# Keys and queries made feature-major ahead of a delta-rule recurrence, and two steps of its order moved

## The chip, the cores and the metric

The kernel runs on one core of one Trainium2 chip. The metric is the device time in microseconds (us) of one execution. A core has a matmul engine (PE, with its weight loads PEld), a vector engine (DVE), a scalar engine (ACT), a general engine (POOL), a queue engine (SP) from which every transfer of this kernel is issued, and 16 DMA engines.

## The reference

Input is x of 8 batches by 512 tokens by 128 features. After a layer norm it is projected to 8 heads of queries, keys and values of 64 features, and to a decay and a beta for 8 modes of each head. A key or a query is rotated (a rotary embedding whose frequencies differ by head and mode) and normalised, and each mode keeps a 64 by 64 state:

```
S = S * exp(g);  kv = k^T S;  S = S + k (v - kv) beta;  o = q^T S        (once per token)
rotary(x) = [x1*cos + x2*sin, -x1*sin + x2*cos]                          (x1, x2: halves of 64 features)
```

The outputs of the modes are mixed with softmax weights, gated and projected. A second layer norm and 8 experts, of which 2 are chosen per token, follow. Everything is float32.

## The kernel before, in words

The program has five stages with a full barrier between them: `prepare` (small constants), `project`, `tables` (sines and cosines), `recurrence`, `experts`.

**project** goes over 8 batches of 4 tiles of 128 tokens. PE forms queries, keys, values and gates of a tile; ACT copies them out of PSUM and squares queries and keys; DVE sums the squares and, one batch later, writes normalised keys and queries into `win` (L470), POOL their negated first halves (L508), so that a row of `win` is 96 wide: 64 features and the negated half once more. SP stores `win` as token rows (`KQ_s`, L246), values (`V_s`) and decays (`G_s`, `EG_s`).

**tables** makes, head by head, a cosine and a sine plane for all modes (ACT, L590 and L593) and stores both (L554) together with the columns of decays (`COL_s`, one transfer of 3 MB).

**recurrence** goes over 64 sequences n (a head and a batch). Tokens stand in chunks of 64 (8 chunks c), and each chunk is two blocks of 32 tokens. The loop runs over steps k and is a software pipeline over four sequences: in step k the recurrence of sequence k is solved, scores of a = k+1 are formed, keys and queries of b = k+2 are rotated, and those of t = k+3 are turned from token rows to feature rows. The turn is a matmul of `win` against the identity (PE, L1021, four groups of 8 matmuls) followed by a copy from PSUM (ACT, L787) into `kqT`; its four planes are the keys, the keys with their halves exchanged and signed, and the same of the queries.

In a step each engine runs a fixed list. DVE takes 8 score chunks out of PSUM with their decay factors (`take`, L885), among them rotates keys and queries by tables (L902, L903, L909), transposes the blocks to lanes (L915), runs 30 pairs of an elimination (L922, L923) and transposes back (L933 into `TM`, L934 into `XO`). PE forms the scores (L1059, L1063; three PSUM banks `SP` in rotation, so that score 3 needs the bank of take 0), the merges of the two blocks' inverses (L1043 first, L1045 second part; they need `TM` and `XO`), and then chunk by chunk values, reads, outputs and the state (L1097, L1106, L1132, L1120, L1111). ACT makes the decay factors (`exp`, L795), copies merges (L778, L780), residuals (L808), decayed states (L815), weighted keys (L802), W (L863), S (L868) and the outputs O (L876, once per step, the last thing in it).

The order inside a step is written by hand: `PE_PLACES` and `ACT_PLACES` say which piece of the sequences ahead is issued at which of 16 places among the 8 chunks ("score 6" is a score chunk of a, "next 0" one of b, "keys 2" the keys by token, "turn 1" a turn). No planner or scheduler is in play; engines wait on semaphores alone. SP also has a fixed list, so that a transfer that waits holds those behind it.

Of the kernel before, what the change touches and what calls it, by code (L numbers as in the profile page):

```python
# [37 lines left out]
WIN = DK * 3 // 2  # L38
# [38 lines left out]
def program(nc, x, Wq, Wk, Wv, Wbeta, Wtg, mode_logits, log_decay, omega_log, Wg, Wo, gate_w, w13, w2,  # L77
# [5 lines left out]

    KQ_s = dram("KQ_s", (H, B, 128, NT, 2 * WIN))
    V_s = dram("V_s", (H, B, SPAN, SUPER, DV))
    G_s = dram("G_s", (H, B, 2, M, T))
    EG_s = dram("EG_s", (H, B, M, T))
    COL_s = dram("COL_s", (H, B, 128, 3, PAIRS, SUPER))
    TAB_s = dram("TAB_s", (H, 2, 2, HALF, PAIRS, T))
# [95 lines left out]
def project(nc, sems, fresh, x, wq, wk, wv, wbt, rho, tri, ones_c, ident, XN_s, raw, KQ_s, V_s, G_s, EG_s):  # L185

    with ExitStack() as ctx:
# [3 lines left out]
        def ps(name, shape):  # L191
# [9 lines left out]
        ssq, less = sb("ssq", [128, 2, 2, NT, H]), sb("less", [128, 2, 2, NT, H])  # L201
        win = sb("win", [128, NT, H, 2 * WIN])
# [4 lines left out]
        QB, KB = [ps(f"q{i}", [128, 512]) for i in range(2)], [ps(f"k{i}", [128, 512]) for i in range(2)]  # L207
        VB, ZB = ps("v", [128, 512]), ps("z", [128, NT, 2 * HM])
        GB, TB = ps("g", [128, 2, NT, HM]), ps("t", [128, 512])

        (l_x0, l_x1, l_x2, dve_s, xn_done, xt_done, xt_copied, pe_q, pe_k, pe_z, pe_v, freed_q, k_copied, freed_k, freed_v,
         summed, std_in, std_out, ss_in, ss_out, logs_in, logs_out, decay_in, g_done, sums, gt_done, raw_s, exp_in, exp_out,
         lowered, flipped, q_done, halves, put_x0, put_x1, put_v0, put_v1, put_g, put_k) = sems[:39]
        l_x, put_x, put_v = (l_x0, l_x1, l_x2), (put_x0, put_x1), (put_v0, put_v1)

        def in_order(begin, tile, after, end):

            begin(0)
            for b in range(B + 1):
                for i in range(NT):  # L220
                    if b < B:
                        tile(b, i)
                    if b:
                        after(b - 1, i)
                if b < B:
                    end(b)
                    if b + 1 < B:
                        begin(b + 1)

        with nc.Block() as block:  # L230
            @block.sync
            def _(sp):
                def load(b):
                    sp.dma_start(xs[:, b % 3], x[b].rearrange("(i p) d -> p i d", p=128)).then_inc(l_x[b % 3], 16)

                def late(b):

                    sp.wait_ge(gt_done, 3 * (b + 1))
                    for h in range(H):
                        for u, rows in enumerate((gt, gt2)):  # L240
                            sp.dma_start(G_s[h, b, u], rows[M * h:M * h + M, :]).then_inc(put_g, 16)
                        sp.dma_start(EG_s[h, b], egt[M * h:M * h + M, :]).then_inc(put_g, 16)
                    sp.wait_ge(q_done, b + 1)
                    sp.wait_ge(halves, 2 * NT * (b + 1))
                    for i in range(NT):
                        sp.dma_start(KQ_s[:, b, :, i, :].rearrange("h p e -> p h e"), win[:, i, :, :]).then_inc(put_k, 16)  # L246

                for b in range(3):
                    load(b)
                for b in range(B):  # L250
                    sp.wait_ge(xt_copied, b + 1)
                    sp.dma_start(XN_s[b], xT[:, b % 2]).then_inc(put_x[b % 2], 16)
                    if b + 3 < B:
                        sp.wait_ge(xt_done, b + 1)
                        load(b + 3)
                    if b:
                        late(b - 1)
                    sp.wait_ge(freed_v, NT * (b + 1))
                    for i in range(NT):
                        for c2 in range(2):  # L260
                            sp.dma_start(V_s[:, b, :, 2 * i + c2, :].rearrange("h t e -> t h e"),
                                         vv[64 * c2:64 * c2 + 64, b % 2, i, :, :]).then_inc(put_v[b % 2], 16)
                late(B - 1)
                for u in range(2):
                    sp.wait_ge(put_x[u], 16 * (B // 2))
                    sp.wait_ge(put_v[u], 16 * 2 * NT * (B // 2))
                sp.wait_ge(put_g, 16 * 3 * H * B)
                sp.wait_ge(put_k, 16 * NT * B)

            @block.tensor  # L270
            def _(pe):
# [9 lines left out]
                def tile(b, i):  # L281

                    n = NT * b + i
                    lhsT = xT[:, b % 2, 128 * i:128 * i + 128]
                    if i == 0:
                        pe.wait_ge(xt_copied, b + 1)
                    if n >= 2:
                        pe.wait_ge(freed_q, 2 * (n - 1))
                    pe.matmul(QB[n % 2][:, :], lhsT, wq[:, :], start=True, stop=True).then_inc(pe_q, 1)
                    if n >= 2:  # L290
                        pe.wait_ge(freed_k, n - 1)
                    pe.matmul(KB[n % 2][:, :], lhsT, wk[:, :], start=True, stop=True).then_inc(pe_k, 1)
# [3 lines left out]
                    if n:  # L296
                        pe.wait_ge(freed_v, n)
                    pe.matmul(VB[:, :], lhsT, wv[:, :], start=True, stop=True).then_inc(pe_v, 1)
# [16 lines left out]
                in_order(begin, tile, after, lambda b: None)  # L315

            @block.scalar
            def _(act):
# [11 lines left out]
                def tile(b, i):  # L330

                    n = NT * b + i
                    act.wait_ge(pe_q, n + 1)
                    if i == 0 and b >= 2:
                        act.wait_ge(q_done, b - 1)
                        act.wait_ge(halves, 2 * NT * (b - 1))
                    act.copy(qk[:, b % 2, 0, i, :], QB[n % 2][:, :]).then_inc(freed_q, 1)
                    if n >= 2:
                        act.wait_ge(summed, 2 * (n - 2) + 1)
                    act.activation(sqq[:, n % 2, 0, :], QB[n % 2][:, :], ACT.Square).then_inc(freed_q, 1)  # L340
                    act.wait_ge(pe_k, n + 1)
                    act.copy(qk[:, b % 2, 1, i, :], KB[n % 2][:, :]).then_inc(k_copied, 1)
                    if n >= 2:
                        act.wait_ge(summed, 2 * (n - 2) + 2)
                    act.activation(sqq[:, n % 2, 1, :], KB[n % 2][:, :], ACT.Square).then_inc(freed_k, 1)
                    act.wait_ge(pe_v, n + 1)
                    if i == 0 and b >= 2:
                        act.wait_ge(put_v[b % 2], 16 * 2 * NT * (b // 2))
                    act.copy(vv[:, b % 2, i, :, :], VB[:, :].rearrange("p (h d) -> p h d", h=H)).then_inc(freed_v, 1)

                def after(b, i):
# [7 lines left out]
                    elif i == 2:  # L359
                        act.wait_ge(sums, b + 1)  # L360
                        if b:
                            act.wait_ge(put_g, 16 * 3 * H * b)
# [12 lines left out]

                def end(b):
# [9 lines left out]
                in_order(begin, tile, after, end)  # L386

            @block.vector
            def _(dve):
# [28 lines left out]
                def tile(b, i):  # L418

                    n = NT * b + i  # L420
                    dve.wait_ge(freed_q, 2 * n + 2)
                    dve.tensor_reduce(ssq[:, b % 2, 0, i, :], sqq[:, n % 2, 0, :].rearrange("p (h d) -> p h d", h=H), AX_X, ALU.add).then_inc(summed, 1)
                    dve.wait_ge(freed_k, n + 1)
                    dve.tensor_reduce(ssq[:, b % 2, 1, i, :], sqq[:, n % 2, 1, :].rearrange("p (h d) -> p h d", h=H), AX_X, ALU.add).then_inc(summed, 1)
# [19 lines left out]
                def after(b, i):  # L444

                    if i == 0:
# [5 lines left out]
                        if b >= 2:  # L452
                            dve.wait_ge(halves, 2 * NT * (b - 1))
                        dve.tensor_scalar(less[:, b % 2], ssq[:, b % 2], -1.0, None, ALU.mult).then_inc(flipped, 1)
# [7 lines left out]
                    elif i in (1, 2):  # L462
                        query = i == 2
                        if i == 1:
                            dve.wait_ge(k_copied, NT * (b + 1))
                            if b:
                                dve.wait_ge(put_k, 16 * NT * b)
                        at = WIN if query else 0
                        for t in range(NT):
                            last = dve.tensor_tensor(win[:, t, :, at:at + DK],  # L470
                                                     qk[:, b % 2, 0 if query else 1, t, :].rearrange("p (h d) -> p h d", h=H),
                                                     bcast(ssq[:, b % 2, 0 if query else 1, t, :], 2, DK), ALU.mult)
                        if query:
                            last.then_inc(q_done, 1)
                        else:
                            v(last)
# [13 lines left out]
                in_order(begin, tile, after, end)  # L490

            @block.gpsimd
            def _(pool):
                def after(b, i):

                    if i not in (1, 2):
                        return
                    query = i == 2
                    at = WIN + DK if query else DK
                    if i == 1:  # L500
                        pool.wait_ge(flipped, b + 1)
                        pool.wait_ge(k_copied, NT * (b + 1))
                        if b:
# [1081 lines left out]
```

## Time and profile before

| what | value |
|---|---|
| median of 3 runs | 4353.59 us (4347.05 to 4381.92) |
| profiled execution, span | 4385.0 us, 0.7% over the median |
| PE busy | 3813.9 us, 87% |
| DVE busy | 3552.6 us, 81% |
| ACT busy | 2905.5 us, 66% |
| POOL busy | 380.0 us, 9% |
| stages | prepare and project 0 to 275, tables to 351, recurrence to 3910, experts to 4385 |

Busy shares are means over the stages. The recurrence is 81% of the span, and there the two engines with the highest share are PE and DVE. One step of it can be measured from one copy of O to the next.

### The profile page before, as it was taken

The page shows a single profiled execution, that of the slowest core. Times are in us where ns is not written, and L with a number is a line of the kernel's source. Part 1 is how long each engine was busy: PE and PEld are TensorE (multiplying, and loading weights), DVE is VectorE, ACT ScalarE, POOL GpSimd, SP SyncE. Part 2 cuts the span into 40 slices and gives each one's busy share as a digit, 9 for nine tenths or more (in the row PEclk, how much of TensorE's full clock was granted, in tenths as well). Part 3 has the DMA queues.
Part 4 walks back from the last instruction along what each step waited for, and adds up shares of the span by engine and source line. Part 5 has one row for each costly group of instructions (what it writes and reads, how often), then busy time and mean ns, then how long its engine had stood idle before and what let it go on. Part 6 is the DMA issues. An engine that isn't in the chain of part 4 may idle for free. (4 is left out here: it accounts for less than half of the span.)

```text
span 4385.0 us, 193447 instructions
## 1 busy us (share of the span) xinstructions
PE 3813.9 (87%) x85713; PEld 3121.1 (71%) x85713; DVE 3552.6 (81%) x6909; ACT 2905.5 (66%) x9768; POOL 380.0 (9%) x220
## 2 busy tenths in 40 slices
PE   5513898999999999998999899999998999979999
PEld 2203787788778878777877778777777787766666
DVE  5676898888889988888898889889898988835665
ACT  5743677777677777777776767777677777744443
POOL 1230010000001000000000001000000000000000
PEclk8756899999899999999999989999999999989999
DMA  4664122222222222222221222232222222121110
GB/s 115 166 173 118 49 57 76 57 57 62 70 57 57 69 69 60 62 53 68 57 66 48 75 57 57 59 77 65 53 58 68 66 56 61 45 67 32 34 34 8
DMA packets 311716, 289.21 MB, mean 66 GB/s; under 512 B 137816, under 2 KB 250336, under 8 KB 308832
## 3 DMA queue, kind: packets, MB, share of 16 engines
q1 hardware_dynamic: 310880, 276.83, 24.5%
q8 instruction: 675, 11.06, 1.1%
q14 instruction: 161, 1.32, 0.1%
HBM read 215.92 MB, written 60.82 MB: 63 GB/s over the span
## 5 line engine op out<-in xcount | busy, mean ns | idle before, releaser
L922 DVE TENSOR_TENSOR run_EL<-run_XL 128x30 f32<-128x30 f32 (+14 forms) x1920 | 643.4, 335 | 66.0
L923 DVE TENSOR_TENSOR run_XL<-run_XL,run_EL 128x30 f32<-128x30 f32 (+14 forms) x1920 | 637.3, 332 | 66.0
L1059 PE MATMUL run_SP<-run_KP 64*32 64x128 f32 x8192 | 581.4, 283 | 21.7 <-DVE run_KP L909 12.2
L992 POOL TENSOR_TENSOR run_DB<-run_DB,run_below 128x1024 f32<-128x1024 f32 x128 | 306.5, 2395 | 3213.9 <-DVE run_KP L909 1758.5
L795 ACT ACTIVATE run_DB<-run_DB,run_col 128x64 f32<-128x64 f32 x2048 | 541.4, 350 | 4.7 <-POOL run_DB L992 1.0
L885 DVE TENSOR_TENSOR run_SC<-run_SP,run_DB 128x512 f32<-128x512 f32 x512 | 341.0, 685 | 248.9 <-ACT run_DB L795 156.3
L1059 PEld LDWEIGHTS run_SP<-run_KP 64*32 64x32 f32 x8192 | 426.5, 111 | 94.5 <-issue 68.1
L802 ACT ACTIVATE run_KD<-run_PR,run_col 128x64 f32<-128x64 f32 x2048 | 481.9, 329 | 17.0 <-PE run_PR L1078 9.1
L808 ACT ACTIVATE run_R<-run_KS,run_col 128x64 f32<-128x64 f32 x1792 | 417.1, 325 | 83.2 <-PE run_KS L1086 83.0
L1063 PE MATMUL run_SP<-run_KP 64*32 64x64 f32 x8192 | 413.9, 231 | 8.6 <-issue 8.6
L815 ACT ACTIVATE run_Sdec<-run_S,run_decay 128x64 f32<-128x64 f32 x1536 | 416.3, 372 | 0.0
L1021 PE MATMUL run_PR<-ident,run_win 128*64 128x128 f32 x4096 | 288.4, 284 | 135.0 <-DMA run_win<-KQ_s 113.3
L868 ACT COPY run_S<-run_KS 128x256 f32<-128x256 f32 x448 | 167.3, 373 | 348.2 <-PE run_KS L1120 345.1
L1106 PE MATMUL run_WP<-run_R,run_XN 64*64 64x64 f32 x7168 | 302.4, 223 | 84.7 <-ACT run_R L808 73.5
L1097 PE MATMUL run_WP<-run_V,run_XN 64*64 64x64 f32 x8192 | 356.2, 229 | 16.8 <-issue 16.1
L902 DVE TENSOR_TENSOR run_tmpv<-run_tab,run_kqT 128x1024 f32<-128x1024 f32 x256 | 313.8, 1226 | 60.3 <-ACT run_kqT L787 58.0
L1132 PE MATMUL run_OB<-run_W,run_SC 128*64 128x64 f32 x4096 | 357.5, 232 | 4.5 <-issue 3.1
L1106 PEld LDWEIGHTS run_WP<-run_R,run_XN 64*64 64x64 f32 x7168 | 246.6, 135 | 158.6 <-ACT run_R L808 128.7
L1078 PE MATMUL run_PR<-ident,run_KP 64*64 64x64 f32 x8192 | 301.7, 224 | 56.3 <-ACT run_KD L802 51.9
L1021 PEld LDWEIGHTS run_PR<-ident,run_win 128*64 128x64 f32 x4096 | 229.6, 141 | 165.0 <-DMA run_win<-KQ_s 113.7
L1078 PEld LDWEIGHTS run_PR<-ident,run_KP 64*64 64x64 f32 x8192 | 267.4, 137 | 111.3 <-issue 101.6
L1097 PEld LDWEIGHTS run_WP<-run_V,run_XN 64*64 64x64 f32 x8192 | 307.6, 144 | 35.1 <-issue 34.9
(200 smaller groups left out, 7523.7 us busy)
## 6 DMA issues: line engine op xcount, KB each, us to landing
run_DB<-G_s SPq DMA_DIRECT2D x512, 128.0 KB, 2.9
run_EG<-EG_s SPq DMA_DIRECT2D x128, 512.0 KB, 6.7
KQ_s<-proj_win SPq DMA_DIRECT2D x32, 768.0 KB, 7.5
run_win<-KQ_s SPq DMA_DIRECT2D x64, 384.0 KB
run_tab<-TAB_s SPq DMA_DIRECT2D x64, 256.0 KB, 7.0
run_V<-V_s SPq DMA_DIRECT2D x128, 128.0 KB, 3.1
V_s<-proj_vv SPq DMA_DIRECT2D x64, 128.0 KB, 3.1
TAB_s<-tab_tab SPq DMA_DIRECT2D x64, 128.0 KB, 2.4
```

Source lines behind the costliest of these rows:

```text
L795: last = act.activation(DB[:, p, c, :], DB[:, p, c, :], ACT.Exp, bias=col[:, n % 3, 0, p, c:c + 1])
L802: last = act.activation(KD[:, n % 2, p, c, :], token_rows[:, c % 2, p, :], ACT.Copy, scale=col[:, n % 3, 2, p, c:c + 1])
L808: last = act.activation(R[:, p, :], KS[:, 0, p, :], ACT.Copy, scale=col[:, k % 3, 1, p, c:c + 1])
L815: last = act.activation(Sdec[:, p, :], S[:, c % 2, p, :], ACT.Copy, scale=decay[:, k % 2, p, c:c + 1])
L922: v.link(dve.tensor_tensor(e, bcast(XL[:, r + 1:, r], 2, done), bcast(XL[:, r, 0:done], 1, rows), ALU.mult))
L923: less = dve.tensor_tensor(XL[:, r + 1:, 0:done], XL[:, r + 1:, 0:done], e, ALU.subtract)
L1021: last = pe.matmul(PR[1][64 * e:64 * e + 64, 128 * i:128 * i + 128], win[:, i, off:off + DK], ident[:, :], start=True, stop=True)
L1059: pe.matmul(out[64 * e:64 * e + C, p].rearrange("p (z u) i -> p z (u i)", z=2), KP[f, key, p, t0:t1], KP[f, kq, p, t0:t0 + SPAN], start=Tr ...
L1063: last = pe.matmul(out[64 * e + C:64 * e + SPAN, p, 0::3, :], KP[f, key, p, t1:t1 + C], KP[f, kq, p, t1:t1 + C], start=True, stop=True)
L1078: last = pe.matmul(token_rows[f, z, p, :], KP[f, n % 3, p, t0:t0 + SPAN], ident[f, f], start=True, stop=True)
L1097: last = pe.matmul(WP[f, 0, p, :], XN[f, p, c, :], V[f, k % 2, c, :], start=(p == 0), stop=(c == 0 and p == PAIRS - 1))
L1106: last = pe.matmul(WP[f, 0, p, :], XN[f, p, c, :], R[f, p, :], start=False, stop=(p == PAIRS - 1))
```

## The change

Keys and queries are turned in `project` instead of in `recurrence`. DVE writes both normalised halves (`unit`), POOL has nothing left to do there; a new piece `flush`, two batches behind the tiles, transposes 128 tokens by 128 features (key and query of a head side by side) with PE and copies the result to `kqF` with ACT for even heads and DVE for odd ones, and SP stores 2 MB per batch in rows of 2 KB. The negated half is gone; instead `tables` makes a third plane, minus the sine, and a table load picks it for one half of the rows. `KQ_s`, `V_s`, `G_s` and `EG_s` have the batch first, so that SP issues 1 + 3 + 2 + 1 stores per batch (XN, G and EG, V, KQ) and not 1 + 24 + 8 + 4.

```diff
-                for i in range(NT):
-                    sp.dma_start(KQ_s[:, b, :, i, :].rearrange("h p e -> p h e"), win[:, i, :, :])
+                        sp.dma_start(KQ_s[b - 2], kqF[:, b % 2]).then_inc(put_k[b % 2], 16)
...
+                        for t in range(NT):
+                            last = pe.transpose(FB[u][:, 128 * t:128 * t + 128],
+                                                unit[:, b % 2, t, h].rearrange("p z f -> p (z f)"), ident[:, :])
...
+                    act.copy(kqF[:, b % 2, 2 * i, :], FB[0][:, :]).then_inc(fill_a, 1)
+                    dve.tensor_copy(kqF[:, b % 2, 2 * i + 1, :], FB[1][:, :]).then_inc(fill_v, 1)
...
+                    act.activation(tab[:, u, 2], ang[:, u], ACT.Sin, scale=-1.0).then_inc(done, 1)
...
-                            for k in range(2):
+                            for k in range(3):
                                 sp.dma_start(TAB_s[h, k, e, :, q::2, :], tab[at:at + 32, u, k])
```

In `recurrence` the matmuls of L1021 and the copies of L787 are gone. `kqT` is double-buffered and filled by 6 loads per step (1 MB; before 384 KB in one load of `win`), which stand first in SP's list of the step. DVE waits for these loads where it waited for ACT's copies, and steps begin at -2.

```diff
-        STEPS = range(-3, NSEQ)
+        STEPS = range(-2, NSEQ)
...
-        PE_PLACES = [[], ["merge"], ["score 6"], ["score 7"], ["keys 0"], ["next 0"], ["keys 1"], [],
+        PE_PLACES = [[], ["score 6", "merge"], [], ["score 7"], ["keys 0"], ["next 0"], ["keys 1"], [],
...
+                    for e in range(2):
+                        rows = slice(64 * e, 64 * e + DK)
+                        sp.dma_start(kqT[rows, n % 2, 0::2, :], both).then_inc(l_kq, 16)
+                        for half in range(2):
+                            at, other = 64 * e + HALF * half, HALF * (1 - half)
+                            sp.dma_start(kqT[at:at + HALF, n % 2, 1::2, :], both[other:other + HALF]).then_inc(l_kq, 16)
...
+                    prepare_part(k, "exp 4")
                     if real(k):
                         merged(k, 1, 0)
-                    prepare_part(k, "exp 4")
...
-                        dve.wait_ge(act_t, 4 * (b + 1))
+                        dve.wait_ge(l_kq, 96 * (b + 1))
...
-                        else:
-                            pe.wait_ge(act_t, 4 * min(k + 3, NSEQ))
+                        elif k:
+                            pe.wait_ge(act_m, 6 * k)
```

PE at the second merge's second half, before. L1097 is the first chunk's value matmuls, L1045 the merge, L1120 the state's first write, and L1059 and L1063 are scores.

```order
L1059 MATMUL run_SP<-run_KP 32x128 x2
L1063 MATMUL run_SP<-run_KP 32x2x32 x2
L1097 MATMUL run_WP<-run_V,run_XN 64x64 x8
L1045 MATMUL run_PR<-run_XO,run_ZM 64x32 x32
L1120 MATMUL run_KS<-run_W,run_KD 64x64 x8
L1097 MATMUL run_WP<-run_V,run_XN 64x64 x8
```

The same place now (L1089 is the old L1097, L1051 and L1055 the scores, L1037 the merge, L1112 the state).

```order
L1089 MATMUL run_WP<-run_V,run_XN 64x64 x8
L1051 MATMUL run_SP<-run_KP 32x128 x2
L1055 MATMUL run_SP<-run_KP 32x2x32 x2
...
L1037 MATMUL run_PR<-run_XO,run_ZM 64x32 x32
L1112 MATMUL run_KS<-run_W,run_KD 64x64 x8
L1089 MATMUL run_WP<-run_V,run_XN 64x64 x8
```

A whole score group (score 6) stands between the values of the first chunk and the merge; it stood after the outputs of the next chunk.

PE across a step's end, before: the last reads of step k-1, a turn, the last outputs, and the first merge of step k.

```order
L1106 MATMUL run_WP<-run_R,run_XN 64x64 x8
L1021 MATMUL run_PR<-ident,run_win 64x128 x8
L1132 MATMUL run_OB<-run_W,run_SC 64x64 x4
L1043 MATMUL run_PR<-run_TM,run_SC 32x32 x32
L1059 MATMUL run_SP<-run_KP 32x128 x2
```

The same place now.

```order
L1098 MATMUL run_WP<-run_R,run_XN 64x64 x8
L1124 MATMUL run_OB<-run_W,run_SC 64x64 x4
L1035 MATMUL run_PR<-run_TM,run_SC 32x32 x32
L1051 MATMUL run_SP<-run_KP 32x128 x2
```

The turn that stood between the last reads and the last outputs is gone, as are the other three of the step.

ACT at a step's start, before: O (L876), the merges' copies, then exp 4 and exp 5 (L795, eight in a row).

```order
L787 COPY run_kqT<-run_PR 128x512
L876 COPY run_O<-run_OB 128x256
L778 COPY run_ZM<-run_PR 128x4x4x32
L771 ACTIVATE run_XN<-run_XO 32x32x32
...
L780 ACTIVATE run_XN<-run_PR 128x4x4x32
L795 ACTIVATE run_DB<-run_DB,run_col 128x64 x8
L863 COPY run_W<-run_WP 128x256
```

The same place now.

```order
L884 COPY run_O<-run_OB 128x256
L794 COPY run_ZM<-run_PR 128x4x4x32
L787 ACTIVATE run_XN<-run_XO 32x32x32
...
L804 ACTIVATE run_DB<-run_DB,run_col 128x64 x4
L796 ACTIVATE run_XN<-run_PR 128x4x4x32
L804 ACTIVATE run_DB<-run_DB,run_col 128x64 x4
L871 COPY run_W<-run_WP 128x256
```

Four of the eight exponentials now stand ahead of the copy that waits for the second merge, and the turned copy is gone.

## Rows read from the trace of the kernel before

**Rows 1.** Windows: length, busy time per engine (instructions), granted clock, DMA share, GB/s
```profile
0.00:275.00 275.00, 133.51 (x384) 67.48 (x384) 169.32 (x309) 161.72 (x284) 49.56 (x68) 0.78 0.58 153
506.00:3910.00 3404.00, 3150.97 (x81148) 2683.85 (x81142) 2932.98 (x5502) 2432.81 (x8910) 290.68 (x122) 0.95 0.23 60
```

**Rows 2.** Timeline of ACT: first and last copy of O (64 in all)
```profile
504.46 0.38 ACT L876 COPY run_O<-run_OB 128x256 f32<-128x256 f32 x1
...
3909.49 0.37 ACT L876 COPY run_O<-run_OB 128x256 f32<-128x256 f32 x1 [0.77 <-PE run_OB L1132]
```

**Rows 3.** Windows of two steps in succession, from one copy of O to the next
```profile
1916.05:1966.35 50.30, 48.17 (x1308) 40.98 (x1307) 45.30 (x86) 38.40 (x143) 4.78 (x2) 1.00 0.25 62
1966.35:2020.90 54.55, 51.07 (x1276) 43.60 (x1273) 48.23 (x91) 37.77 (x141) 4.76 (x2) 0.91 0.21 57
```

**Rows 4.** Groups by line, 506 to 3907 us: busy, mean ns, idle before, releasers
```profile
L885 DVE TENSOR_TENSOR run_SC<-run_SP,run_DB 128x512 f32<-128x512 f32 x493 | 328.3, 685 | 238.9 <-ACT run_DB L795 148.6 <-PE run_SP L1063 88.0
...
L902 DVE TENSOR_TENSOR run_tmpv<-run_tab,run_kqT 128x1024 f32<-128x1024 f32 x243 | 295.9, 1218 | 43.7 <-ACT run_kqT L787 41.5
...
L1021 PE MATMUL run_PR<-ident,run_win 128*64 128x128 f32 x3840 | 263.8, 279 | 11.0 <-issue 11.0
...
L787 ACT COPY run_kqT<-run_PR 128x512 f32<-128x512 f32 x240 | 144.5, 602 | 36.2 <-PE run_PR L1021 34.5
```

**Rows 5.** Timeline of DVE, one step from L933 to L933, its waits in brackets
```profile
1907.03 2.10 DVE L933 STREAM_TRANSPOSE run_TM<-run_XL 128x1024 f32<-128x1024 f32 x1
1908.99 1.97 DVE L934 STREAM_TRANSPOSE run_XO<-run_XL 128x1024 f32<-128x1024 f32 x1
...
1913.80 0.69 DVE L885 TENSOR_TENSOR run_SC<-run_SP,run_DB 128x512 f32<-128x512 f32 x1 [1.52 <-PE run_SP L1063]
1916.19 1.23 DVE L902 TENSOR_TENSOR run_tmpv<-run_tab,run_kqT 128x1024 f32<-128x1024 f32 x1 [1.70 <-ACT run_kqT L787]
...
1924.21 0.69 DVE L885 TENSOR_TENSOR run_SC<-run_SP,run_DB 128x512 f32<-128x512 f32 x1 [2.50 <-ACT run_DB L795]
...
1962.80 2.11 DVE L933 STREAM_TRANSPOSE run_TM<-run_XL 128x1024 f32<-128x1024 f32 x1
```

**Rows 6.** Timeline of PE: a merge of the first step, and the second step's start
```profile
1924.01 2.05 PE L1045 MATMUL run_PR<-run_XO,run_ZM 32*64 32x32 f32 x64
...
1966.22 1.20 PE L1043 MATMUL run_PR<-run_TM,run_SC 32*32 32x32 f32 x64
1967.59 0.30 PE L1059 MATMUL run_SP<-run_KP 64*32 64x128 f32 x2 [0.18 <-DVE run_SC L885]
...
1972.83 1.24 PE L1045 MATMUL run_PR<-run_XO,run_ZM 32*64 32x32 f32 x23 [0.71 <-issue]
...
1976.89 3.62 PE L1045 MATMUL run_PR<-run_XO,run_ZM 32*64 32x32 f32 x64
```

**Rows 7.** Timeline of SP: stores of project's last batch, first loads of recurrence
```profile
254.14 1.01 SPq L241 DMA_DIRECT2D G_s<-proj_gt  x2
...
262.69 4.85 SPq L246 DMA_DIRECT2D KQ_s<-proj_win  x4
...
359.30 3.67 SPq L712 DMA_DIRECT2D run_tab<-TAB_s  x8
```

**Rows 8.** Timeline of DVE: the first rotation of recurrence
```profile
372.81 1.22 DVE L902 TENSOR_TENSOR run_tmpv<-run_tab,run_kqT 128x1024 f32<-128x1024 f32 x1 [15.01 <-ACT run_kqT L787]
```

**Rows 9.** The page's part 6: issues, KB each, median us from issue to landing
```profile
run_tab<-TAB_s SPq DMA_DIRECT2D x64, 256.0 KB, 7.0
```

**Rows 10.** Windows of two stretches of the tables stage
```profile
290.00:315.00 25.00, 0.00 (x0) 0.00 (x0) 24.32 (x27) 22.62 (x34) 9.28 (x9) 0.50 0.58 136
315.00:350.00 35.00, 0.00 (x0) 0.00 (x0) 23.23 (x27) 12.92 (x13) 0.00 (x0) 0.50 0.98 232
```

**Rows 11.** Groups by line of the tables stage, 275 to 351 us
```profile
L590 ACT ACTIVATE tab_tab<-tab_ang 128x1024 f32<-128x1024 f32 x8 | 8.5, 1057 | 27.8 <-DVE tab_ang L581 17.7 <-DMA TAB_s<-tab_tab 10.1
```

**Rows 12.** Groups by line of project, 13 to 275 us: a DVE read of PSUM
```profile
L436 DVE TENSOR_SCALAR proj_z<-proj_bank_z 128x512 f32<-128x512 f32 x8 | 5.4, 679 | 0.0
```

More of the change, by code:

```diff
@@ L222, in in_order @@
                         tile(b, i)
-                    if b:
+                    if 1 <= b <= B:
                         after(b - 1, i)
+                    if b >= 2:
+                        flush(b - 2, i)
                 if b < B:
@@ L228, in in_order, with nothing @@
                         begin(b + 1)
+        def nothing(*place):
+            pass
         with nc.Block() as block:
@@ L263, in _ @@
-                late(B - 1)
+                for b in range(B + 2):
+                    if b < B:
+                        sp.wait_ge(xt_copied, b + 1)
+                        sp.dma_start(XN_s[b], xT[:, b % 2]).then_inc(put_x[b % 2], 16)
+                        if b + 3 < B:
+                            sp.wait_ge(xt_done, b + 1)
+                            load(b + 3)
+                    if 1 <= b <= B:
+                        sp.wait_ge(gt_done, 3 * b)
+                        for u, rows in enumerate((gt, gt2)):
+                            sp.dma_start(G_s[b - 1, u], rows[:, :]).then_inc(put_g, 16)
+                        sp.dma_start(EG_s[b - 1], egt[:, :]).then_inc(put_g, 16)
+                    if b < B:
+                        sp.wait_ge(freed, item(b, NT - 1, VALUE) + 1)
+                        for c2 in range(2):
+                            sp.dma_start(V_s[b, :, :, c2].rearrange("t i h v -> t i (h v)"),
+                                         vv[64 * c2:64 * c2 + 64, b % 2].rearrange("t i h v -> t i (h v)")).then_inc(put_v[b % 2], 16)
+                    if b >= 2:
+                        sp.wait_ge(fill_a, H // 2 * (b - 1))
+                        sp.wait_ge(fill_v, H // 2 * (b - 1))
+                        sp.dma_start(KQ_s[b - 2], kqF[:, b % 2]).then_inc(put_k[b % 2], 16)
@@ L281, in tile, with put @@
                 def tile(b, i):
-                    n = NT * b + i
                     lhsT = xT[:, b % 2, 128 * i:128 * i + 128]
+                    def put(what, by):
+                        m = item(b, i, what)
+                        if m >= RING:
+                            pe.wait_ge(freed, m - RING + 1)
+                        pe.matmul(PB[m % RING][:, :], lhsT, by[:, :], start=True, stop=True).then_inc(pe_p, 1)
                     if i == 0:
                         pe.wait_ge(xt_copied, b + 1)
[L287 to L292, printed above, removed]
+                    put(QUERY, wq)
+                    put(KEY, wk)
                     if i == 0 and b:
@@ L313, in after, with flush @@
                     last.then_inc(sums, 1)
-                in_order(begin, tile, after, lambda b: None)
+                def flush(b, i):
+                    if i == 0:
+                        pe.wait_ge(k_unit, b + 1)
+                        pe.wait_ge(q_unit, b + 1)
+                    for u, filled in enumerate((fill_a, fill_v)):
+                        h = 2 * i + u
+                        if H * b + h >= 2:
+                            pe.wait_ge(filled, H // 2 * b + i)
+                        for t in range(NT):
+                            last = pe.transpose(FB[u][:, 128 * t:128 * t + 128],
+                                                unit[:, b % 2, t, h].rearrange("p z f -> p (z f)"), ident[:, :])
+                        last.then_inc(pe_f, 1)
+                in_order(begin, tile, after, flush, nothing)
             @block.scalar
@@ L384, in end @@
                     act.activation(ez[:, b % 2], z[:, b % 2], ACT.Exp, scale=-1.0).then_inc(logs_out, 1)
-                in_order(begin, tile, after, end)
+                in_order(begin, tile, after, flush, end)
             @block.vector
@@ L488, in after, with flush @@
                             dve.wait_ge(lowered, B)
[L490 to L503, printed above, removed]
-                            pool.wait_ge(put_k, 16 * NT * b)
-                    else:
-                        pool.wait_ge(freed_q, 2 * NT * (b + 1))
-                    for t in range(NT):
-                        pool.tensor_tensor(win[:, t, :, at:at + HALF],
-                                           qk[:, b % 2, 0 if query else 1, t, :].rearrange("p (h d) -> p h d", h=H)[:, :, 0:HALF],
-                                           bcast(less[:, b % 2, 0 if query else 1, t, :], 2, HALF), ALU.mult).then_inc(halves, 1)
-                in_order(lambda b: None, lambda b, i: None, after, lambda b: None)
+                def flush(b, i):
+                    if i == 0 and b >= 2:
+                        dve.wait_ge(put_k[b % 2], 16 * (b // 2))
+                    dve.wait_ge(pe_f, H * b + 2 * i + 2)
+                    dve.tensor_copy(kqF[:, b % 2, 2 * i + 1, :], FB[1][:, :]).then_inc(fill_v, 1)
+                in_order(begin, tile, after, flush, end)
         fresh()
@@ L560, in _ @@
                 for u in range(2):
[L561 removed]
+                    sp.wait_ge(put[u], 16 * 12 * (H // 2))
                 sp.wait_ge(put_c, 16)
@@ L711, in load_tab @@
                                 at = 64 * e + HALF * half
-                                sp.dma_start(tab[at:at + HALF, k], TAB_s[h, k, e]).then_inc(l_tab, 16)
+                                sp.dma_start(tab[at:at + HALF, k], TAB_s[h, k + (k and half), e]).then_inc(l_tab, 16)
                         if h:
@@ L780, in merged @@
                         act.activation(XN[:, :, cs, C:], got, ACT.Copy, scale=-1.0).then_inc(act_m, 1)
-                def turned(t, r):
-                    act.wait_ge(pe_t, 4 * t + r + 1)
-                    if r == 0 and t:
-                        act.wait_ge(rot_k, 2 * t)
-                        act.wait_ge(rot_q, 2 * t)
-                    act.copy(kqT[:, r, :], PR[1][:, :]).then_inc(act_t, 1)
                 def exponential(n, c):
@@ L839, in prepare_part @@
                         exponential(k + 2, i)
-                    if kind == "turn" and real(k + 3):
-                        turned(k + 3, i)
                 for k in STEPS:
```

203 lines of the change are left out of this document (83 added, 120 removed).

## The prediction

> **What bounds the kernel now.** I read the windows by stage first, then the copies of O, two steps in succession, the groups by line, and the timelines of DVE and PE around a step's start.
>
> The recurrence decides: 3404 of 4385 us [rows 1]. There are 63 steps from the first copy of O at 504.46 to the last at 3909.49 [rows 2]: 3405.03 / 63 = **54.05 us per step**. In a quick step of 50.30 us PE is busy 48.17 us at a granted clock of 1.00: PE is then the bound, with about 2 us open. In the next step, 54.55 us, the clock is 0.91 and PE is busy 51.07 [rows 3]. So PE binds both; 4.25 us between them is the price of a stretch at the lower clock.
>
> How many stretches are there? Of the two levels, 2.4 and 1.2 GHz, the second is half. 0.91 over 54.55 us means 0.09 / 0.5 x 54.55 = 9.8 us at half clock. Over the recurrence the clock is 0.95 [rows 1], that is 0.05 / 0.5 x 54.05 = 5.4 us per step, or **0.55 stretches per step**. 50.30 + 0.55 x 4.25 = 52.64; the 1.41 us that remain up to 54.05 I put down to the steps in which the tables of another head are loaded and to small stalls, and leave unchanged.
>
> Where a stretch begins is seen at the start of the second step [rows 6]: the first merge takes 1.20 us, PE idles 0.18 us until DVE has emptied a score bank and then 0.71 us inside a merge, and the same merge that had taken 2.05 us takes 3.62.
>
> DVE is close behind. One of its steps runs from the transposition at 1907.03 to that at 1962.80, 55.77 us, with waits of 1.52 + 1.70 + 2.50 = 5.72 us [rows 5]: **50.05 us of its own chain**. Over the recurrence it waits 148.6 us for ACT's exponentials, 88.0 for PE's scores and 41.5 for turned copies, 278.1 in all, 4.4 per step [rows 4]. That is the most the steps can give, 63 x 4.4 = 278 us.
>
> **The change, part by part.**
>
> *Turns.* Gone from PE: 263.8 us, 4.2 per step; from ACT: 144.5 us, 2.3 per step [rows 4]. PE's quick step falls to about 50.30 - 4.2 = 46.1, below DVE's 50.05. So in a quick step the bound changes hands, and only 0.25 us of the 4.2 is seen.
>
> *Exponentials and score 6.* Four exponentials leave ACT's wait for the second merge; DVE's 2.50 us wait at 1924.21 is one for them [rows 5]. Score 6 fills PE between two pieces that wait for ACT. Both remove waits of DVE, so they count inside the 4.4 and not beside it. Score 6 needs the bank of take 3; a late take 3 would now hold the second merge, and behind it all of PE's list. Take 3 follows 2.45 us of products after the wait at 1916.19, which is over before the merge at 1924.01 [rows 5, 6], so I price it at 0, at most at the 2.50 us of the present wait.
>
> *What is late next.* When DVE binds, PE reaches the step's end early and waits for DVE's first transposition. After it PE has a merge of 1.20 us; score 3 needs the bank of take 0, which comes after the second transposition (1.97 us) and a take of 0.685 [rows 4 to 6]. PE idles 1.97 + 0.685 - 1.20 = 1.5 us there, where it idled 0.18, besides what it waits before. That is the same place from which the clock fell. I expect more stretches, 0.8 to 0.9 per step. PE has 50.05 - 46.1 = 4 us to spare, so a stretch costs less than 4.25; bounded by 0 (fully hidden) and 4.25 (it lies on the merges, for which ACT and the solve wait), I take 2.25, about the middle, since one part of the stretch lies on merges and the other on scores that run ahead. A step is then 50.05 + 1.41 + 0.85 x 2.25 = 53.4, that is -0.65, and 63 x -0.65 = **-41 us**.
>
> The row on the clock bears on a rule of the Trainium skill, "TensorE: Matmul & The Clock Gate", Part 1 (the HAM clock gate): a monitor sets the clock by how busy PE has recently been. The rule speaks against taking work out of a PE-bound step; with the stretches unchanged at 0.55 the sum here would be 50.05 + 1.41 + 0.55 x 2.25 = 52.7, or -85 us, and with one in every step it is the second rival below. The trace agrees so far that the fall in rows 6 follows idle time.
>
> *Loads.* 1 MB instead of 384 KB per step, 12 GB/s more on 60, with DMA engines 23% busy [rows 1]; they stand a whole step ahead of use, so 0. Six issues in place of one hold SP's later loads: the 8 issues of a table load took 3.67 us [rows 7], about 0.46 each, hence 2.3 us for five more; the loads of the decays behind them wait for later takes anyway. Price 0, at most 2.3 us per step if these loads were what the exponentials wait for. Values are now read in runs of 256 B, a step ahead too: 0.
>
> *Start of recurrence.* The first rotation came at 372.81 after four turns [rows 8]; the table load was issued from 359.30 to 362.97 [rows 7] and lands some 7 us later [rows 9], so it can start near 370: **-3 us** (0 to -11, the latter with no wait for tables).
>
> *Tables.* 32 more stores of 128 KB, 4.19 MB. From 315 us on the DMA engines are 98% busy at 232 GB/s; before that 58% [rows 10]. All of it at 232 GB/s takes 18 us; the 12 stores that belong to the first 24 fit into the unused 42% of 25 us (2.4 MB), and the other 20 take 11.3 us. One more sine per head is 1.06 us [rows 11], in front of the first store only: **+13 us** (11 to 19).
>
> *Project.* 32 copies more on ACT and on DVE, at about 0.60 and 0.68 us [rows 4, 12], 19 and 22 us over eight batches; DVE is busy 169 and ACT 162 of 275 us [rows 1], so they fit beside the stores, but a part may show. POOL's work goes. SP's last batch runs from 254.14 to 267.54 [rows 7], of which 24 stores of decays take 8.55; most of that goes, some 7 us. The tail gains a last flush, four rounds of PE and copies, and one store of 2 MB: about 7. **0 us** (-10 to +15).
>
> *Sum.* -41 + 13 + 0 - 3 = -31 on the profiled execution, whose 4385.0 us is 31 over the median. Taken from the median, 4353.59 - 31 = 4322; I write **4322 us**, -0.7%. The stages after the recurrence do not change.
>
> **Rivals.**
>
> *The stretches vanish or hide.* DVE binds every step and the spare 4 us of PE swallow the lower clock: 50.05 + 1.41 = 51.46, -2.6 per step, -163, with the other terms **4200 us**. If every listed wait went, -278, 4085. For it: PE's 4 us to spare, and exponentials ahead of the merges. Against it: idle at the merges grows by 1.3 us.
>
> *A stretch in every step at nearly full price.* The new idle at score 3 lowers the clock just when the merges come, for which ACT copies and the solve wait, so that the spare time, which lies at the step's end, does not help. At 0.85 stretches of 4.25: 50.05 + 1.41 + 3.6 = 55.07, +1.0 per step, +64; with tables and start **4428 us**; at one per step 4470. It decides from (54.05 - 51.46) / 4.25 = 0.61 stretches per step on. For it: such a stretch today costs 4.25 in full although DVE and ACT wait. Against it: when a stretch makes PE the bound again, PE no longer idles for DVE, and the cause goes; that holds the count below one.
>
> *The wait only moves.* DVE waits for loads, or for exponentials behind late decays, instead of copies, and nothing is gained in the recurrence: +10 from tables and start, **4364 us**. For it: waits at ACT and PE are chained. Against: the loads are a step ahead.
>
> **How the numbers follow.** 1% of the time, about what can be told from no change, is 43.5 us: 4310 to 4397. Chances: forecast 0.46 (4275 to 4375; 0.17 of it under 4310), no stretches 0.24, full price 0.20, moved wait 0.10. Faster: 0.17 + 0.24 + 0.01 = **0.42**; slower: 0.18 of the full-price case and 0.07 of project or tables beyond their bounds, **0.25**; within 1%: **0.33**. The range is 4180 to 4430: it takes in the vanished stretches at 4200, the full price at 0.85, and leaves 0.2 for the ends beyond.
>
> **What will show it.** Right: no L1021 and L787 work; DVE's waits under 2 us in quick steps, which come near 50.0; PE idle of about 1.5 us at score 3 with DVE as its releaser; granted clock of the recurrence at 0.93 or less; tables stage some 13 us longer. If the clock stays at 0.95 or above and steps come near 51.5, the first rival holds; at 0.92 and 55 us, the second. If DVE waits for kqT's loads or its exponentials are as late as now, the third. The forecast is wrong above all if a stretch's price in the new order is near 0 or near 4.25, since that one term moves the sum by 120 us either way.

## The result and the profile after

The changed kernel took **4385.01 us** (median of 20 runs, 4364.77 to 4403.86) against 4361.4 us (20 runs, 4338.81 to 4385.5): a ratio of **1.0054**, 95% interval 1.0035 to 1.0072. It is slower by half a per cent, where 0.7% faster was forecast.

The two profiled executions do not show this directly. That of before spans 4385.0 us, some 25 above its median of 20 runs; that of after 4373.0, some 10 below its own (a run's time is 1.8 us longer than its span). What they show well is what changed inside. First the recurrence and the first and last copy of O after (windows, with the columns of [rows 1], then the timeline of ACT):

```profile
506.00:3910.00 3404.00, 3055.58 (x77592) 2571.23 (x77589) 2954.20 (x5530) 2327.13 (x8704) 292.51 (x123) 0.92 0.30 72
```
```profile
515.19 0.37 ACT L884 COPY run_O<-run_OB 128x256 f32<-128x256 f32 x1 [0.77 <-PE run_OB L1124]
...
3898.24 0.37 ACT L884 COPY run_O<-run_OB 128x256 f32<-128x256 f32 x1 [0.77 <-PE run_OB L1124]
```

The first copy comes at 515.19, not 504.46 [rows 2]; the 63 steps take (3898.24 - 515.19) / 63 = 53.70 us, not 54.05. PE's clock is 0.92, not 0.95 [rows 1]: 0.08 / 0.5 x 53.70 = 8.6 us of a step at half clock where it was 5.4. Behind the last copy 474.8 us are left, where it was 475.5.

The waits of DVE, and those of PE on DVE, after, over 520 to 3850 us (total us, times, longest):

```profile
DVE run_SC L893 <- ACT run_DB L804: 156.6, 92, 6.0
DVE run_SC L893 <- PE run_SP L1055: 76.6, 100, 3.8
DVE run_tmpv L910 <- PE run_OB L1124: 14.3, 14, 1.4
```
```profile
PE run_SP L1051 <- DVE run_SC L893: 44.7, 37, 1.4
```

4.2 us per step were taken off PE, and DVE's waits fell only from 275.4 us in the same window (278.1 in the longer one of [rows 4]) to 247.5. The wait for turned copies is gone; that for exponentials is as long as it was (145.9 before in this window), and PE now waits for DVE at score 3 in 37 steps, up to 1.4 us, where it was 2.4 us in 7 steps. One such step, PE after (L1035 and L1037 are the first and second merge):

```profile
889.34 1.20 PE L1035 MATMUL run_PR<-run_TM,run_SC 32*32 32x32 f32 x64
...
891.94 0.33 PE L1051 MATMUL run_SP<-run_KP 64*32 64x128 f32 x2 [1.41 <-DVE run_SC L893]
...
893.69 1.92 PE L1035 MATMUL run_PR<-run_TM,run_SC 32*32 32x32 f32 x64
...
897.39 3.62 PE L1037 MATMUL run_PR<-run_XO,run_ZM 32*64 32x32 f32 x64
```
```profile
889.28:948.01 58.73, 52.18 (x1242) 44.05 (x1244) 51.50 (x94) 36.62 (x138) 5.15 (x3) 0.85 0.27 64
```

Read it beside [rows 6]: the same merge as there takes 1.20 us, then come 1.41 us of idle, and the next two merges take 1.92 and 3.62 us, 1.6 and 1.8 times what they take at full clock (1.20 and 2.05 in [rows 6]). By the record of the granted clock the fall came at 892.1, 0.2 us behind the idle. That step lasts 58.73 us at a clock of 0.85, 0.15 / 0.5 x 58.73 = 17.6 us at half speed.

The stages ahead: SP before, then SP and DVE after:

```profile
275.14 0.35 SPq L544 DMA_DIRECT2D tab_pos<-in_c_pos_dram  x1
...
351.08 0.34 SPq L655 DMA_DIRECT2D run_below<-in_c_mat_dram  x1
```

```profile
263.23 6.53 SPq L271 DMA_DIRECT2D KQ_s<-proj_kqF  x2
276.87 0.33 SPq L548 DMA_DIRECT2D tab_pos<-in_c_pos_dram  x1
...
369.89 0.34 SPq L659 DMA_DIRECT2D run_below<-in_c_mat_dram  x1
...
381.27 3.67 SPq L725 DMA_DIRECT2D run_tab<-TAB_s  x8
```
```profile
394.65 1.23 DVE L910 TENSOR_TENSOR run_tmpv<-run_tab,run_kqT 128x1024 f32<-128x1024 f32 x1 [18.03 <-DMA run_tab<-TAB_s]
```

The tables stage starts its loads at 276.87 (before 275.14) and the recurrence its own at 369.89 (before 351.08). The first rotation waits for the tables, whose loads stand behind the six new ones, and comes at 394.65, 21.8 us later than in [rows 8].

### The profile page after: what moved, and what is told of

Same layout as the page of the kernel before. It is cut to its first block and busy times, and to the rows that moved or that the text cites. A ratio compares the mean times of both kernels' runs of the same rounds, so it can differ in the third digit from the quotient of the medians.

```text
span 4373.0 us, 185342 instructions
## 1 busy us (share of the span) xinstructions
PE 3716.5 (85%) x81873; PEld 3010.4 (69%) x81873; DVE 3566.5 (82%) x6933; ACT 2805.1 (64%) x9552; POOL 329.4 (8%) x156
## 5 line engine op out<-in xcount | busy, mean ns | idle before, releaser
L1051 PE MATMUL run_SP<-run_KP 64*32 64x128 f32 x8192 | 652.1, 306 | 201.8 <-DVE run_KP L917 139.3
L1051 PEld LDWEIGHTS run_SP<-run_KP 64*32 64x32 f32 x8192 | 472.1, 120 | 283.4 <-issue 247.7
L1055 PE MATMUL run_SP<-run_KP 64*32 64x64 f32 x8192 | 459.6, 245 | 10.6 <-issue 10.6
L1089 PE MATMUL run_WP<-run_V,run_XN 64*64 64x64 f32 x8192 | 361.7, 231 | 20.2 <-issue 19.3
L871 ACT COPY run_W<-run_WP 128x256 f32<-128x256 f32 x512 | 193.3, 378 | 238.4 <-PE run_WP L1098 164.6
L1037 PEld LDWEIGHTS run_PR<-run_XO,run_ZM 32*64 32x64 f32 x8192 | 305.2, 157 | 54.9 <-issue 45.3
L1112 PEld LDWEIGHTS run_KS<-run_W,run_KD 64*64 64x64 f32 x7168 | 251.7, 137 | 128.0 <-issue 79.4
L1089 PEld LDWEIGHTS run_WP<-run_V,run_XN 64*64 64x64 f32 x8192 | 310.9, 146 | 41.9 <-issue 37.2
L1037 PE MATMUL run_PR<-run_XO,run_ZM 32*64 32x32 f32 x8192 | 322.0, 238 | 19.5 <-issue 19.5
L1078 PE MATMUL run_KS<-run_S,run_KP 64*64 64x64 f32 x7168 | 319.4, 230 | 17.0 <-ACT run_S L876 10.3
```

The costliest lines, as they stand in the source:

```text
L1037: last = pe.matmul(to[64 * e:64 * e + SPAN], ZM[two, p, c, :], XO[two, p, c, :], start=True, stop=True)
L1051: pe.matmul(out[64 * e:64 * e + C, p].rearrange("p (z u) i -> p z (u i)", z=2), KP[f, key, p, t0:t1], KP[f, kq, p, t0:t0 + SPAN], start=Tr ...
L1055: last = pe.matmul(out[64 * e + C:64 * e + SPAN, p, 0::3, :], KP[f, key, p, t1:t1 + C], KP[f, kq, p, t1:t1 + C], start=True, stop=True)
L1089: last = pe.matmul(WP[f, 0, p, :], XN[f, p, c, :], V[f, k % 2, c, :], start=(p == 0), stop=(c == 0 and p == PAIRS - 1))
```

## The experiments

Two theories after the result. **A**: taking PE's work away made it idle at score 3, the clock falls there more often and longer, and merges at half clock eat what was gained. **B**: DVE's wait for exponentials only moved, from take 4 to take 6, because exp 6 stands on ACT behind the last copy of a merge. By gaps in DVE's list the wait at take 4 fell from 2.5 to 0.3 us per step, and that at take 6 rose from 0.8 to 2.2.

All ratios are to the kernel before, measured in the same jobs. Half-clock time and falls are counted from the granted clock's record between the first and the last copy of O: how long it stood at half per step, and how many of its falls came within 5 us after a copy of O.

```
kernel                                  ratio (95%)             step us  half us  early falls
before                                  1                       54.05    5.1      3
after                                   1.0054 (1.0035-1.0072)  53.70    8.7      23
1 8 matmuls at score 3                  0.9853 (0.9816-0.9890)  52.70    3.7      0
2 exp 6 earlier                         1.0011 (0.9980-1.0042)  54.20    10.0     26
3 both                                  0.9867 (0.9831-0.9902)  53.04    4.5      0
4 before + the two moves                1.0058 (1.0031-1.0085)  54.14    2.9      2
5 8 matmuls elsewhere                   0.9998 (0.9972-1.0023)  53.60    4.9      1
6 after, moves undone                   1.0233 (1.0190-1.0275)  55.17    14.6     50
7 moves undone, 8 matmuls at score 3    0.9979 (0.9957-1.0000)  53.32    6.0      22
8 score 6 back, 8 matmuls at score 3    0.9955 (0.9919-0.9992)  53.10    6.2      5
9 4 matmuls at score 3                  0.9858 (0.9823-0.9892)  52.51    4.5      2
10 16 matmuls at score 3                1.0092 (1.0058-1.0126)  54.10    3.2      0
11 two planes                           0.9996 (0.9976-1.0017)  53.83    9.4      28
```

Half-clock time and steps are those of one profiled execution each, the ratios those of all runs. The limit of 5 us tells where in a step the clock falls, not how often: within 10 us of a copy of O there are 24 falls before (3.8 us of half clock per step) and 43 after (6.9 us).

Inside the traces the early falls go with PE's wait for DVE at score 3, step by step. After, all 23 lie in the 38 steps of the 63 that have this wait, and none in the other 25; in the second kernel all 26 in 38 steps, in the sixth all 50 in 53.

**1. Fill the idle.** In the changed kernel:

```diff
+                def fill(count):
+                    for i in range(count):
+                        pe.matmul(PR[1][0:64, 128 * (i % 4):128 * (i % 4) + 128], ident[:, 0:64], ident[:, :], start=True, stop=True)
...
                     if real(k):
                         merge(k, 0, 0)
+                        if k:
+                            pe.wait_ge(act_m, 6 * k)
+                            fill(8)
                     prepare_part(k, "score 3")
```

> The changed kernel with 8 matmuls of identity against identity put between the first merge and score 3, where PE waits 1.4 us for DVE; they write a bank that the next merge overwrites. Theory A (the new idle of PE at score 3 lowers the clock, and the merges then cost twice): the half-clock time of the recurrence falls from about 8.7 to 5.5 us per step or less, granted clock 0.95 or more, steps 1 to 2 us shorter, ratio to the kernel before about 0.98 to 0.99. Theory B (the wait of DVE for exponentials only moved from take 4 to take 6, since exp 6 stands behind ACT's last copy of a merge): clock or not, DVE's wait at take 6 stays near 2.2 us and the ratio stays within 1.000 to 1.008. If the matmuls only cost, 1.01.

Work that nothing uses makes the kernel 2.0% faster than the change was, and 1.5% faster than before. The start of a step, PE (L1143 is the added work):

```profile
1847.80 1.20 PE L1035 MATMUL run_PR<-run_TM,run_SC 32*32 32x32 f32 x64
1848.93 1.96 PE L1143 MATMUL run_PR<-ident 128*64 128x128 f32 x16
...
1851.82 1.20 PE L1035 MATMUL run_PR<-run_TM,run_SC 32*32 32x32 f32 x64
```

It takes 1.96 us, not 1 as I had thought. The next merge of the step takes 1.20 us where in the step shown above it took 1.92, and no fall of the clock is left within 5 us of a step's start. Theory A holds as far as its place goes. What is left are falls later in the step, most of them behind idle time for which the profile shows no cause, as here:

```profile
1856.22 2.48 PE L1037 MATMUL run_PR<-run_XO,run_ZM 32*64 32x32 f32 x49 [1.63 <-issue]
```

**2. Exp 6 ahead of the copy.**

```diff
-        ACT_PLACES = [["merge"], ["exp 6"], ["exp 7"],
+        ACT_PLACES = [["exp 6", "merge"], [], ["exp 7"],
```

> The changed kernel with exp 6 issued on ACT ahead of the copy of the second merge's second half, where ACT idles, and not after it. Theory B (DVE's wait for exponentials moved to take 6): that wait falls from 2.2 us to under 0.5 per step, the step by 1 to 2 us, ratio to the kernel before 0.975 to 0.99. Theory A (the clock at the merges sets the step): the wait shifts once more, to PE's scores or the next merge, the clock stays at about 0.92, ratio 1.000 to 1.006.

DVE's waits in this kernel:

```profile
DVE run_SC L893 <- PE run_SP L1055: 243.0, 104, 5.8
DVE run_SC L893 <- ACT run_DB L804: 17.2, 30, 2.7
```

The wait for exponentials is gone, 156.6 to 17.2 us, and as much is waited for scores instead (76.6 to 243.0 us), now at take 7 (3.0 us per step). The ratio went down by 0.4%; the two intervals overlap. So B describes where the wait stands and, as far as this can tell, not what sets the time.

**3. Both.**

> Both edits, the 8 matmuls ahead of score 3 and exp 6 ahead of the last merge's copy. If A and B each hold a part: clock at 0.95 or more and DVE's waits under 2 us per step, steps near 51.5, ratio 0.965 to 0.98. If A alone: as the first. If B alone: as the second.

As 1 alone; exp 6 adds nothing there either.

**4. The two moves alone, on the kernel before.** Score 6 and exp 4 as in the change, turns kept.

```diff
-        PE_PLACES = [[], ["merge"], ["score 6"], ["score 7"],
+        PE_PLACES = [[], ["score 6", "merge"], [], ["score 7"],
...
+                    prepare_part(k, "exp 4")
+                    if real(k):
                         merged(k, 1, 0)
-                    prepare_part(k, "exp 4")
```

> The kernel before with only the two moves: exp 4 ahead of the second merge's copy on ACT and score 6 ahead of the last merge on PE; the turns stay in the recurrence. Theory B: DVE's wait at take 4 (2.5 us per step) goes to take 6 and nothing is gained, ratio 0.998 to 1.003. Theory A says the moves are harmless and PE keeps its work, clock 0.95: ratio 0.99 to 1.00. If score 6 holds the merge: slower, 1.005 to 1.01, with the clock lower as well.

Slower by 0.6%, though its half-clock time is the lowest of all: here the clock isn't the reason. DVE's waits, over 510 to 3850 us:

```profile
DVE run_SC L886 <- ACT run_DB L795: 103.6, 109, 4.4
DVE run_SC L886 <- PE run_SP L1064: 89.2, 89, 6.2
DVE run_tmpv L903 <- ACT run_kqT L787: 76.9, 59, 4.1
```

Exponentials cost 45 us less than in [rows 4], turned copies 35 more. In sum the waits are 270 us and not 278, so they don't show the loss, and the profiled execution, the quickest of its 12 runs and 16 us below their median, hardly can. The two moves were not tried one by one here, so the cause stays open.

**5. The same matmuls elsewhere.** In chunk 4, behind "keys 2", none at score 3 (with the wait for that step's merge copies).

```diff
-                     ["keys 2"], [], ["keys 3"],
+                     ["keys 2"], ["fill"], ["keys 3"],
```

> The changed kernel with the same 8 matmuls per step as in the filler run, but in chunk 4 behind keys 2, where a turn stood, and none at score 3. Theory A (it is the idle at score 3 that lowers the clock): the clock still falls within 5 us of the step's start in some 20 steps, half-clock time stays at 8 us per step or more, ratio to the kernel before 1.002 to 1.008. If any extra work of PE keeps the clock up: ratio 0.985 to 0.99 as with the filler at score 3.

The falls did not stay as A had said: 1 in place of 23, half-clock time 4.9 us. The waits fit this: between 520 and 3850 us PE waits nowhere for DVE. I take it that PE comes to the step's end later, and so no longer waits there. The idle and the falls went together, but here the added work lies on PE's way: 0.9998, 1.4% above the filler that lies in the idle. It is still 0.6% below the change without filler, and the two intervals do not meet: work of no use pays outside the idle too, where it takes the idle away, only less.

**6. Both moves undone in the changed kernel.** The reverse of the diff of 4.

> The changed kernel with both moves undone: exp 4 behind the second merge's copy, score 6 behind the last merge; keys and queries stay transposed in the projections. The two moves alone on the kernel before gave 1.0058. If they cost as much here, the ratio falls by 0.004 to 0.006, to about 1.000; if the moves only pay once the turns are gone (DVE being the bound then), the ratio rises to 1.010 or more, with a wait of 2.5 us at take 4.

Transposing ahead of the recurrence alone costs 2.3%. PE's waits for DVE and the clock:

```profile
PE run_SP L1051 <- DVE run_SC L893: 70.3, 51, 1.4
...
PE run_PR L1035 <- DVE run_TM L941: 39.6, 43, 1.5
```
```profile
520.00:3820.00 3300.00, 3023.82 (x73540) 2567.96 (x73536) 2824.71 (x5274) 2210.78 (x8247) 281.97 (x119) 0.87 0.30 72
```

51 waits at score 3, 50 early falls, a clock of 0.87, and 4.0 us of waiting at take 4 per step. My first expectation (the moves cost here as well) fell: with the turns gone they bring 1.8%.

**7. Moves undone, with the filler; 8. only score 6 put back, with the filler.**

> Both moves undone and the 8 matmuls ahead of score 3. If the moves cost: under the filler run's 0.985, some 0.980. If they pay: 0.990 or more. The clock should be as in the filler run, 0.96 in the recurrence.

> The 8 matmuls ahead of score 3, exp 4 ahead as in the change, only score 6 back behind the last merge. If score 6 ahead of the merge is what costs (the merge, W and the whole chain of the solve start later by a score group): below 0.985, some 0.980. If it pays, 0.988 or more; with it DVE's wait at take 6 should grow.

The filler brings 2.5% without the moves too. The moves pay 1.3% on top of it, of which score 6 ahead of the last merge makes 1.0 (0.9955 to 0.9853). In the seventh, PE waits at another place, ahead of the first merge, and there are again 22 early falls, though short ones (at most 6.8 us each; 10.2 us or more after). Its clock, 0.94, stays below the 0.96 expected:

```profile
PE run_PR L1035 <- DVE run_TM L941: 69.5, 44, 2.7
```

**9 and 10. Half and twice the filler** (`fill(4)`, `fill(16)`).

> The filler run with 4 matmuls in place of 8 (about 0.5 us of the 1.4 us that PE waits at score 3). Theory A: half the idle stays, so some of the falls within 5 us of the step's start come back (5 to 15 of the 23), ratio 0.990 to 1.000. If any work there is enough: 0.985 as with 8.

> The filler run with 16 matmuls in place of 8: about 2 us of work in a wait of 1.4 us, so score 3 comes some 0.6 us later in every step. Theory A: the clock is as with 8, and what is seen is the delay, 0 to 0.6 us per step: ratio 0.985 to 0.993. If more work there keeps the clock up in the merges too: below 0.985.

Groups by line over 520 to 3820 us, the filler in 9 and in 10:

```profile
L1143 PE MATMUL run_PR<-ident 128*64 128x128 f32 x496 | 69.2, 284 | 0.0
```
```profile
L1143 PE MATMUL run_PR<-ident 128*64 128x128 f32 x1933 | 224.0, 274 | 0.0
```

Four matmuls are 69.2 / 62 = 1.1 us per step and fit into the 1.4 us of idle; they are as good as eight. Sixteen are 224.0 / 60 = 3.7 us, 2.3 more than the idle; the clock is as good, 0.97, and the step 1.4 us longer than with eight. DVE's waits for scores rose from 64.7 to 124.2 us. Both expectations had the matmuls at half their time, and both ratios missed theirs. In 9 the wait at score 3 is down to at most 0.4 us, and no early fall lies in the 29 steps that still have it. So it is the idle that counts, and beyond it work costs.

**11. The third plane taken away.**

```diff
-                            for k in range(3):
+                            for k in range(2):
...
-                    act.activation(tab[:, u, 2], ang[:, u], ACT.Sin, scale=-1.0).then_inc(done, 1)
...
-                                sp.dma_start(tab[at:at + HALF, k], TAB_s[h, k + (k and half), e]).then_inc(l_tab, 16)
+                                sp.dma_start(tab[at:at + HALF, k], TAB_s[h, k, e]).then_inc(l_tab, 16)
```

> The changed kernel without the third plane: the negative sine is neither made nor stored, and the loads take the sine for both halves (rotations lack their minus sign). It prices the plane. By the traces the tables stage took 93.0 us from project's end to the recurrence's first load, 75.9 before; so 17 us less, ratio 1.0015. By the prediction's term of 13: 1.0024.

The recurrence starts its loads 17.0 us earlier, and the ratio falls by 0.6% (25 us), more than that but with intervals that hold it:

```profile
317.04 33.04 SPq L558 DMA_DIRECT2D TAB_s<-tab_tab  x40
352.90 0.34 SPq L658 DMA_DIRECT2D run_below<-in_c_mat_dram  x1
```

## Why the prediction was wrong, step by step

- **The fixed parts were right in sum, by luck.** Forecast +13, 0 and -3, together +10; the first copy of O came 10.7 us later. One by one: the tables 17 (in 11 to 19, above the 13 taken), project 1.7, the first rotation 3 later and not 3 earlier, counted from the recurrence's first load (24.8 against 21.7 us), because its table loads stand behind six new loads, and the filling of the pipeline 11 us shorter, which had no term and made up for the rest. The loads were right at 0: between 520 and 3850 us DVE waits for none.
- **PE hands the bound to DVE, and idles at score 3: right.** DVE's list without its waits takes 49.8 to 50.4 us in every step after, where 50.05 was forecast. At score 3, 1.5 us of idle were forecast; the longest is 1.41, and it comes in 38 of 63 steps (37 of them in the window above). More stretches were forecast with it, 0.85 per step: 8.6 us at half clock over the 9.8 of a stretch are 0.88. One reading under this was wrong: in [rows 6] the clock falls behind the 0.71 us inside the merge (at 1973.2, 6.8 us behind the copy of O), not at score 3. The change made a new place, ahead of the old one.
- **The price of a stretch was too low: the step that failed.** I put it at 2.25 us, halfway between hidden and 4.25. With 0.88 stretches the measured 53.70 us make (53.70 - 51.46) / 0.88 = 2.55 in the profiled execution, if 51.46 holds. The executions on record allow another estimate. Each has its time and its mean granted clock, so its time at half clock is (1 - clock) / 0.5 of its time. Over the 20 executions of the changed kernel, one us more at half clock goes with 0.32 us more in all (95%: 0.26 to 0.38); over 66 of the kernel before, from the jobs of the experiments, with 0.42 (0.38 to 0.46). A stretch of 9.8 us then costs 4.1 us before, as forecast, and 3.1 after: PE's spare time hides a quarter of it, not half.
- **The count of stretches was that of one execution.** The profiled execution of before lies 25 us above its median. At 0.42 that is 60 us of half clock, 1.0 per step: 5.1 becomes 4.1 us, or 0.42 stretches and not 0.55. That of after has a clock of 0.903 where its 20 executions average 0.8975: 0.8 us per step less than they, so 8.7 becomes 9.5 us, or 0.97 stretches and not 0.85. By these estimates the stretches cost 63 x (0.97 x 3.1 - 0.42 x 4.1) = +81 us; the forecast had 63 x (0.85 x 2.25 - 0.55 x 4.25) = -27.
- **The rest of the step gained more than forecast, which hid part of this.** Without half clock a step is 54.05 - 0.42 x 5.1 = 51.9 us before and 53.70 - 0.32 x 8.7 = 50.9 after, -62 us in all, where 63 x -0.25 = -16 was forecast; the 1.41 us left unchanged did not stay. Together +81 - 62 = +19, near the 23.6 - 10.7 = +13 us that the medians leave for the recurrence. In the pair of profiles the recurrence took 21 us less. These are fits over executions; something else that goes with the clock is not ruled out.
- **The rivals.** "A stretch at nearly full price" had the mechanism and the side, with a price between mine and its own. "The wait only moves" had the nearest number, and is seen in the waits, but curing it alone gave 0.4% (2). "The stretches hide" fell: the spare time of PE was where the clock fell. Over 520 to 3820 us the clock was 0.92 after and 0.96 with PE busier at that one place (1), but 0.87 with the work of the change in another order (6). The rule of the Trainium skill, "TensorE: Matmul & The Clock Gate", Part 1, that the clock follows how busy PE has recently been, spoke against the change; the first two numbers agree, and the third shows that the amount of work alone does not tell.
- **The two moves and the turns.** The moves were priced inside DVE's waits as gains. They gain 1.8% with the turns gone and cost 0.6% with them (6 and 4); I had not seen that the same order can have either sign. Taking the turns away, priced as a small gain, costs 2.3% by itself (6); the filler takes 2.5% off that kernel (7).

## What to carry to other kernels

When the busiest engine loses work, look at what it waits for next and where: here 4.2 us less of PE per step bought up to 1.4 us of idle in front of merges, which take 1.6 to 1.8 times as long at half clock. Such idle can be filled, with no more work than it holds (1.1 us did as well as 2, 3.7 gained nothing). Take a count or a base from more than one execution when the forecast is smaller than the spread of the runs; the clock of each execution tells what the spread is made of.

## What the runs showed of the hardware

Matmuls of no use, 4 per step, gave 4304.85 us against 4368.69 us for the kernel before in the same job; with 8 it was 4320.21 against 4381.06. PE's clock fell in the step shown right behind 1.41 us in which PE waited for DVE, and the early falls lie in the steps with such a wait (23 of 23 after, 50 of 50 in the sixth kernel), but not in those where it is short: none in the 7 steps before (at most 0.8 us) and none in the 29 of the ninth kernel (at most 0.4). Where PE waits ahead of the first merge, they are fewer than the waits (22 with 44; 5 with 31). Idle that the profile calls "issue", such as the 0.71 us in [rows 6] and the 1.63 in the first experiment, is followed by falls too; what it is stays open.
